# First attention of a gated two-layer block: eight narrow exponentials with a bias and a sum on ScalarE for one of two score banks

## Chip, cores and metric

The kernel runs on one core of a Trainium2 chip. The metric is the time of one execution on the device in microseconds (us); lower is better.

## The reference

The block takes 16 sequences of 64 tokens with 128 features and a context of the same shape. It has four sublayers, each added to the tokens with a tanh gate: a first cross-attention with 16 heads of 64, a mixture of 8 experts, a second cross-attention with one head, and a decoder layer with quantised weights, rotary attention and a second mixture. The change touches the softmax of the first:

```python
scores = jnp.einsum('bhqd,bhkd->bhqk', qh, kh) / np.sqrt(HD).astype(np.float32)
causal = jnp.tril(jnp.ones((s, s), bool))
scores = jnp.where(causal, scores, -jnp.inf)
attn = jax.nn.softmax(scores, axis=-1)
out = jnp.einsum('bhqk,bhkd->bhqd', attn, vh)
```

## The kernel before

The program is written engine by engine: each engine has one queue in an order written out by hand, and semaphores tie them. The first attention is a loop of eight steps, j = 0 to 7, one for each pair of heads (`pair_step` on TensorE, ScalarE and VectorE). A step's work stands in the queues so that the projections of pair j + 1 run beside the softmax of pair j.

In a step, TensorE puts the causal mask and 32 small products (L828, L835) into PSUM banks 0 and 1, one bank for each head of the pair: 128 partitions by 8 groups of 64 keys. Then it multiplies the attention of the pair before with the values (L858), in even steps computes the values of the next two pairs (32 blocks of three 128x256 products, L181 to L183), then projects the queries of the next pair into banks 2 and 3 and the keys into banks 6 and 7 (each bank three 128x512 products, L181 to L183), and transposes the normalised probabilities (L845).

VectorE takes the maximum of each group of bank 0 (L1357, tile `mx`), subtracts it and writes to `prob` (L1359), does the same for bank 1, copies one output bank of the pair before (L1464, `room`), and for each head sums the exponentials (L1365, `den`) and takes the reciprocal (L1367, `rden`). In even steps it then copies two banks of values (L1453, `v_sb`), and in all steps but the last half of the new keys with their bias (L1344, `room`). ScalarE does an exponential of 128x512 for each bank in place (L490, function `exp_half`), other halves of the same copies (L538 values, L543 output, L512 queries, L517 keys), and the upper part of the next weights (L552). GpSimd multiplies the probabilities by the reciprocals (L316).

Beside this, a chunk of the last sublayer's weights is quantised in every two steps: VectorE finds ranges and scales (L1412 to L1440), GpSimd scales (L322), ScalarE rounds (L528, `m_round`), GpSimd subtracts the base (L328), ScalarE clips (L533, `m_floor`), VectorE finishes (L1446).

What stands between the two exponentials of ScalarE differs. In odd steps `m_round` is ahead of the first one, and the copy of the output bank (L543) stands between the two; TensorE's key projection into bank 6 waits for this copy, since it overwrites the bank. In even steps the two exponentials stand together, and the value copies and L543 behind them; TensorE's query projections wait for ScalarE's and VectorE's first value copy. The last step (7) has no projections; TensorE adds up the output projection (L929) there.

TensorE's waits before the mask of the next step: bank 0 and bank 1 each wait for VectorE's subtract of that bank (`a_sub`), which has then read the scores.

Of the kernel before, what the change touches and what calls it, by code (L numbers as in the profile page):

```python
# [19 lines left out]
ALU = mybir.AluOpType  # L20
ACT = mybir.ActivationFunctionType
AX = mybir.AxisListType.X

P = 128
B, S, D = 16, 64, 128
# [5 lines left out]
HP0 = 8  # L31
# [19 lines left out]
def build(nc, cst_d, vec_d, x_d, ctx_d, ctx2_d, w0_d, wo0_d, bias_d, gu0_d, d0_d, wx_d, wl_d, wm_d, out_d):  # L51
    with ExitStack() as ctx:
        def sb(name, shape, dt=F32):
            return ctx.enter_context(nc.sbuf_tensor(name, shape, dt))
# [4 lines left out]
        ps = ctx.enter_context(nc.psum_tensor("ps", [P, 8, 512], F32))  # L59
# [31 lines left out]
        prob = sb("prob", [P, 2, 512])  # L91
        attT = sb("attT", [P, NT, P])
        mx = sb("mx", [P, B])
        den = sb("den", [P, B])
        rden = sb("rden", [P, B])
        room = sb("room", [P, 10, TOK])
# [61 lines left out]
        def bank(n):  # L158
            return ps[:, n, :]
# [4 lines left out]
            "ctx_hi", "ctx_lo", "pool_set", "tanh_done", "dve_set", "hi_set", "lo_set",  # L164
            "dve_step", "ve_ready", "rstd_ready", "nrm_ready", "turned", "xh_ready", "xl_ready",
            "x_new",
            "a_w_h", "a_w_l", "a_proj", "a_act", "a_dve", "a_scores", "a_max", "a_sub", "a_exp", "a_sum", "a_den",
            "a_norm", "a_attT", "a_attT_act", "a_attT_dve", "a_out", "a_out_act", "a_out_dve",
            "y_ready", "x_bias", "x_biased", "y_bias_ps", "y_bias_ready", "biases_in",
            "logits", "g_sub", "g_exp", "gates", "gT", "gT_copied", "row0_ps", "row0", "gates_out", "rows_in0", "rows_in1", "rows_in2", "rows_in3",  # L170
# [19 lines left out]
        def per_group(t, n, w, sl=slice(None)):  # L190

            return t.unsqueeze(2).to_broadcast([P, n, w])
# [24 lines left out]

        def dve_base(j, odd):
            return 2 * j + (2 if odd else 1)

        FIRST, ODD, EVEN, LAST = range(4)
        SPLIT = {FIRST: slice(0, 4 * P), EVEN: slice(0, 4 * P), ODD: slice(0, 2 * P)}
# [250 lines left out]
        def _(sc):  # L473
# [8 lines left out]
            def turn_hi(k, scale=1.0, halves=(0, 1)):  # L482
                for c in halves:
                    sc.wait_ge(s["turned"], 2 * k + c + 1)
                    nc.scalar.activation(xh[:, 512 * c:512 * c + 512], bank(4 + c), ACT.Copy,
                                         scale=scale).then_inc(s["xh_ready"], 1)

            def exp_half(n, c, scale):
                sc.wait_ge(s["a_sub"], n + c + 1)
                nc.scalar.activation(prob[:, c, :], prob[:, c, :], ACT.Exp, scale=scale).then_inc(s["a_exp"], 1)  # L490

            def exps(n, scale):
# [53 lines left out]
            def pair_step(j, kind, slot):  # L546
                n = proj_base(j, slot == 0)
                if kind != LAST:

                    sc.wait_ge(s[f"w0_in{slot}"], 8 * (j + 1 - slot) + 16)  # L550
                    sc.wait_ge(s["a_proj"], n)
                    nc.scalar.activation(w_h[:, SPLIT[kind]], wst[:, slot, SPLIT[kind]],  # L552
                                         ACT.Copy).then_inc(s["a_w_h"], 1)
                if kind != FIRST:
                    attT_copies(j - 1)
                if j % 2:
                    m_round(j // 2)
                exp_half(2 * j, 0, 0.125)
                if kind == ODD or kind == LAST:
                    output_in(j)  # L560
                exp_half(2 * j, 1, 0.125)
                if slot == 1:
                    values_in(n + 1, 2, v_sb[:, 0:2, :, :].rearrange("p t s d -> p (t s d)"))
                    values_in(n + 3, 4, v_sb[:, 4:6, :, :].rearrange("p t s d -> p (t s d)"))
                if kind == EVEN:
                    output_in(j)
                if kind != LAST:
                    q = n + (4 if slot == 1 else 0)
                    queries_in(q + 1, 0, slot)
                    queries_in(q + 2, 1, slot)  # L570
                    keys_in(q + 3, slot)
                if j % 2:
                    m_floor(j // 2)
# [204 lines left out]
        def _(pe):  # L778
# [30 lines left out]
            def scores(n, lhs, rhs, mask, nb, w, in_place=None):  # L809

                for c in range(2):
                    if in_place is not None:
                        in_place(c)

                    pe.wait_ge(s["a_sub"], n + c - 1) if not (isinstance(n, int) and n == 0) else None
                    T.matmul(bank(c), idb[:], mask.unsqueeze(1).to_broadcast([P, nb, w]), start=True, stop=False,
                             skip_group_check=True)
                    for b in range(nb):
                        ins = T.matmul(ps[:, c, w * b:w * b + w], lhs(nb * c + b), rhs(nb * c + b), start=False,  # L819
                                       stop=True, skip_group_check=True)  # L820
                    ins.then_inc(s["a_scores"], 1)

            def head_scores(j, first):

                for h in range(2):
                    if not first:
                        pe.wait_ge(s["a_sub"], 2 * j + h - 1)
                    T.matmul(bank(h), idb[:], caub[:].unsqueeze(1).to_broadcast([P, 8, S]), start=True, stop=False,  # L828
                             skip_group_check=True)
                for t in range(NT):  # L830
                    for b in range(2):
                        o, k = P * t + S * b, context_column(t, b)
                        for h in range(2):
                            r = slice(64 * h, 64 * h + 64)
                            ins = T.matmul(ps[64 * b:64 * b + 64, h, S * t:S * t + S], qT[r, o:o + S],  # L835
                                           kT[r, 0, k:k + S], start=False, stop=True, skip_group_check=True)
                            if (t, b) == (NT - 1, 1):
                                ins.then_inc(s["a_scores"], 1)
# [432 lines left out]
        def _(dve):  # L1271
            V = nc.vector
# [75 lines left out]
            turn_lo(0)  # L1348
            keys_in(4, 0, 3)

            def softmax_in(n, nb, w):

                for c in range(2):
                    dve.wait_ge(s["a_scores"], n + c + 1)
                    sc3 = bank(c).rearrange("p (b k) -> p b k", k=w)
                    m = mx[:, nb * c:nb * c + nb]
                    V.tensor_reduce(m, sc3, AX, ALU.max).then_inc(s["a_max"], 1)  # L1357
                    dve.wait_ge(s["a_max"], n + c + 1)
                    V.tensor_tensor(prob[:, c, :].rearrange("p (b k) -> p b k", k=w), sc3, per_group(m, nb, w),  # L1359
                                    ALU.subtract).then_inc(s["a_sub"], 1)  # L1360

            def softmax_sum(n, c, nb, w):
                dve.wait_ge(s["a_exp"], n + c + 1)
                d = den[:, nb * c:nb * c + nb]
                V.tensor_reduce(d, prob[:, c, :].rearrange("p (b k) -> p b k", k=w), AX, ALU.add).then_inc(s["a_sum"], 1)  # L1365
                dve.wait_ge(s["a_sum"], n + c + 1)
                V.reciprocal(rden[:, nb * c:nb * c + nb], d).then_inc(s["a_den"], 1)  # L1367

            def group_range(w, q, a, b):
# [85 lines left out]
            def pair_step(j, kind, slot):  # L1455
                first, last = kind == FIRST, kind == LAST
                n = proj_base(j, slot == 1)
                if not last:
                    w_lo(j + 2, 1 - slot, SPLIT[kind])
                softmax_in(2 * j, 8, S)  # L1460
                if not first:

                    dve.wait_ge(s["a_out"], 2 * j)
                    V.tensor_copy(of_tiles(big[:, bass.ds(j - 1, 1), :], 1), ps[:, 7:8, :].rearrange(  # L1464
                        "p a (i c) -> p a i c", c=P)).then_inc(s["a_out_dve"], 1)
                softmax_sum(2 * j, 0, 8, S)
                softmax_sum(2 * j, 1, 8, S)
                if slot == 0:
                    values_in(n + 2, 3, v_sb[:, 2:4, :, :].rearrange("p t s d -> p (t s d)"))
# [480 lines left out]
```

## Time and profile before

| what | value |
|---|---|
| median of 3 runs | 474.58 us (471.75 to 476.33) |
| the profiled execution, its own time | 474.69 us |
| its span | 472.9 us |
| TensorE busy | 388.4 us, 82% of the span |
| VectorE busy | 332.8 us, 70% |
| ScalarE busy | 204.0 us, 43% |
| GpSimd busy | 188.3 us, 40% |

The profiled execution took 474.69 us, 1.8 us more than its span. In the profile PE is TensorE, PEld its weight load, DVE VectorE, ACT ScalarE, POOL GpSimd, SP the queue that starts transfers. In a row, `ps` is PSUM. A bracket at the end of a timeline row is how long the engine sat idle before the instruction, and which instruction ended that. Some rows merge neighbouring instructions of one kind (x2), so their time is that of both. The eight steps of the first attention lie between 19 us and 109 us of the span.

### The profile page before, as it was taken

Reading aid. Unit: us, or ns where it says so; the run is one execution under the profiler, and the core shown is the slowest. Engines: PE = TensorE matmul, PEld = TensorE weight load, DVE = VectorE, ACT = ScalarE, POOL = GpSimd, SP = SyncE. Lnnn points to the kernel's source line nnn. Section 1 sums busy time; section 2 is a strip of 40 time slices with the busy share of each in tenths; the row PEclk is TensorE's granted clock in tenths of the full one; section 3 lists DMA queues with packets and bytes.
Section 4 is the critical chain, followed back from the end, with each engine's and each line's share of the span. In section 5 each row is a group of like instructions: output and inputs, shape, how many; then the busy total and the mean of one; then the engine's idle time right before and its main releaser. Section 6 shows DMA issues by size and latency. Waiting matters only on the chain.

```text
span 472.9 us, 8651 instructions
## 1 busy us (share of the span) xinstructions
PE 388.4 (82%) x3394; PEld 323.4 (68%) x3394; DVE 332.8 (70%) x758; ACT 204.0 (43%) x364; POOL 188.3 (40%) x184
## 2 busy tenths in 40 slices
PE   1888788889869799972736889989899999999993
PEld 1666566779737687851515777679688778878882
DVE  6479897998747574678897866773767888844435
ACT  3246566547443333341090533341643554644430
POOL 2023344144425566523076055557107534740122
PEclk9998998999978999996756989999899999999998
DMA  8401120101423324000000000012000000000001
GB/s 329 165 24 60 27 63 24 42 2 40 184 81 144 111 95 96 1 0 1 0 0 1 0 1 2 0 60 98 0 2 3 0 1 1 0 2 0 1 2 44
DMA packets 6376, 20.23 MB, mean 43 GB/s; under 512 B 953, under 2 KB 1209, under 8 KB 6081
## 3 DMA queue, kind: packets, MB, share of 16 engines
q1 hardware_dynamic: 6336, 19.70, 12.2%
q8 instruction: 26, 0.43, 0.4%
q14 instruction: 14, 0.11, 0.1%
HBM read 19.13 MB, written 0.56 MB: 42 GB/s over the span
## 4 chain that ended last, share of the span: by engine, by line
PE 49%; DVE 29%; POOL 10%; issue 6%; ACT 5%; DMA 1%; DVEq 0%; POOLq 0%; ACTq 0%
PE ps L1239 9%; PE ps L187 6%; PE ps L188 5%; PE ps L181 4%; PE ps L183 3%; PE ps L819 3%; PE ps L182 3%; PE ps L959 3%; PE ps L929 3%; POOL stg L322 2%; DVE den L1365 2%; PE ps L1014 2%; PE ps L845 2%; DVE mx L1357 2%; DVE prob L1359 2%
## 5 line engine op out<-in xcount | busy, mean ns | idle before, releaser
L1239 PEld LDWEIGHTS ps<-q1s,hid 128*128 128x128 f32 (+1 forms) x512 | 63.8, 190 | 9.0 <-issue 4.5
L1239 PE MATMUL ps<-q1s,hid 128*128 128x128 f32 (+1 forms) x512 | 66.5, 277 | 1.3 <-DVE hid L1769 1.3
L1782 DVE SCALAR_TENSOR_TENSOR hid<-ps,msc,act 128x512 f32<-128x512 f32 x56 | 41.8, 748 | 31.9 <-PE ps L1239 26.0
L761 ACT ACTIVATE act<-ps,msc 128x512 f32<-128x512 f32 x56 | 38.2, 687 | 54.6 <-PE ps L188 52.9
L187 PE MATMUL ps<-xh,w13T 128*128 128x512 f32 x112 | 49.9, 445 | 2.7 <-DVE hid L1782 0.9
L445 POOL TENSOR_TENSOR room<-room,hid 128x512 f32<-128x512 f32 x16 | 20.9, 1305 | 68.0 <-DVE hid L1769 67.7
L188 PE MATMUL ps<-xl,w13T 128*128 128x512 f32 x112 | 44.9, 401 | 0.0
L316 POOL TENSOR_TENSOR prob<-prob,rden 128x512 f32<-128x512 f32 x24 | 24.7, 1046 | 44.5 <-DVE rden L1367 44.5
L371 POOL TENSOR_TENSOR hid<-hid,room 128x512 f32<-128x512 f32 x22 | 29.3, 1335 | 28.6 <-DVE hid L1591 16.3
L1591 DVE TENSOR_TENSOR hid<-act,ps 128x512 f32<-128x512 f32 x22 | 15.1, 684 | 24.9 <-ACT act L634 24.9
L420 POOL TENSOR_TENSOR qbd<-q1s,q2s 128x512 f32<-128x512 f32 x16 | 20.4, 1278 | 28.1 <-DVE q2s L1684 27.4
L490 ACT ACTIVATE prob<-prob 128x512 f32<-128x512 f32 x26 | 16.3, 626 | 34.3 <-DVE prob L1359 34.3
L1357 DVE TENSOR_REDUCE mx<-ps 128x8 f32<-128x512 f32 (+1 forms) x26 | 17.8, 686 | 13.0 <-PE ps L819 11.6
L187 PEld LDWEIGHTS ps<-xh,w13T 128*128 128x128 f32 x112 | 21.6, 193 | 7.8 <-ACT act L761 2.4
L1014 PEld LDWEIGHTS ps<-room,hid 128*128 128x128 f32 x176 | 23.5, 198 | 3.6 <-POOL hid L371 1.9
L322 POOL TENSOR_TENSOR stg<-stg,m_recip 128x896 f32<-128x896 f32 x8 | 13.8, 1726 | 29.8 <-DVE m_lo L1440 29.7
L1014 PE MATMUL ps<-room,hid 128*128 (+1 forms) x176 | 24.2, 283 | 1.0 <-POOL hid L371 1.0
L187 PE MATMUL ps<-xh,wqT 128*128 128x512 f32 x16 | 9.0, 564 | 19.4 <-ACT st L677 10.5
L181 PE MATMUL ps<-xh,gu_h 128*128 128x512 f32 x44 | 20.2, 459 | 5.3 <-DVE gu_l L1585 5.3
L634 ACT ACTIVATE act<-ps 128x512 f32<-128x512 f32 x22 | 12.7, 593 | 27.3 <-PE ps L183 27.3
L787 PE MATMUL ps<-cst,nrm 128*128 128x128 f32 x40 | 8.0, 341 | 20.0 <-DVE nrm L1308 10.2
L188 PEld LDWEIGHTS ps<-xl,w13T 128*128 128x128 f32 x112 | 21.8, 194 | 2.6
(254 smaller groups left out, 1035.3 us busy)
## 6 DMA issues: line engine op xcount, KB each, us to landing
room<-gates_dram SPq DMA_DIRECT2D x10, 512.0 KB, 4.9
stg<-wm_dram SPq DMA_DIRECT2D x8, 448.0 KB, 5.0
wst<-w_dram SPq DMA_DIRECT2D x8, 257.0 KB, 4.7
st<-wm_dram SPq DMA_DIRECT2D x4, 448.0 KB, 4.9
st<-wl_dram SPq DMA_DIRECT2D x1, 1280.0 KB, 9.0
room<-gu_dram SPq DMA_DIRECT2D x1, 1152.0 KB, 6.5
cT<-ctx_dram SPq DMA_DIRECT2D x2, 512.0 KB, 5.6
room<-d_dram SPq DMA_DIRECT2D x1, 704.0 KB, 7.7
```

What stands on the lines that cost most here:

```text
L181: nc.tensor.matmul(out, a_h, b_h, start=start, stop=False, skip_group_check=True)
L187: nc.tensor.matmul(out, a, b_h, start=True, stop=False, skip_group_check=True)
L188: return nc.tensor.matmul(out, a, b_l, start=False, stop=True, skip_group_check=True)
L316: nc.gpsimd.tensor_tensor(pr, pr, per_group(rden[:, nb * c:nb * (c + 1)], nb, w), ALU.mult).then_inc(s["a_norm"], 1)
L322: nc.gpsimd.tensor_tensor(home(n), home(n), per_group(qm["recip"][:, n % 2, :], MT, P), ALU.mult).then_inc(s["m_scaled"], 1)
L371: nc.gpsimd.tensor_tensor(hid[:, c, :], hid1[:, c, :], rows[:, slot, 512 * c:512 * c + 512], ALU.mult).then_inc(s["f_hid"], 1)
L445: nc.gpsimd.tensor_tensor(macc[:, t, :], macc[:, t, :], hid1[:, c, :].rearrange("p (t d) -> p t d", d=D), ALU.add).then_inc(s["m_acc"], 1)
L761: nc.scalar.activation(act[:, c, :], bank(c), ACT.Silu, scale=msc[:, g:g + 1]).then_inc(s["m_act"], 1)
L1014: ins = T.matmul(ps[:, 6 + c, P * t:P * t + P], hid[:, c, P * t:P * t + P], d, start=(first and t == 0), stop=last, skip_group_check=True)
L1239: ins = T.matmul(ps[:, 6 + c, P * t:P * t + P], hid[r, c, P * t:P * t + P], w2T[r, m, :], start=(m == lo and t == 0), stop=(m == hi), skip ...
L1357: V.tensor_reduce(m, sc3, AX, ALU.max).then_inc(s["a_max"], 1)
L1782: V.scalar_tensor_tensor(hid[:, c, :], bank(2 + c), msc[:, g:g + 1], act[:, c, :], ALU.mult, ALU.mult).then_inc(s["m_up"], 1)
```

## The change

For bank 0 of each step, VectorE no longer subtracts and no longer sums. It takes the maximum and multiplies the 128x8 maxima by -0.125 into a new tile `ntop` (`top_in`). ScalarE then reads the scores from PSUM in eight exponentials of 128x64, each with its column of `ntop` as bias and the scale 0.125, and each with its sum written to a column of `den` (`exp_groups`). VectorE's reciprocal for bank 0 waits for these. Bank 1 is as before. Since only bank 1 counts on `a_sub` and `a_sum` now, a function `sub_count` gives the counts, and TensorE's mask into bank 0 waits for `a_exp`. The second attention and the last sublayer's attention keep their form.

```diff
+        def sub_count(n, c):
+
+            return n // 2 + 1 if n < 2 * HP0 else n + c + 1 - HP0
...
+            def exp_groups(j):
+
+                sc.wait_ge(s["a_top"], j + 1)
+                for b in range(8):
+                    g = slice(S * b, S * b + S)
+                    ins = nc.scalar.activation(prob[:, 0, g], ps[:, 0, g], ACT.Exp, scale=0.125, bias=ntop[:, b:b + 1],
+                                               accum_out=den[:, b:b + 1])
+                ins.then_inc(s["a_exp"], 1)
+
             def exp_half(n, c, scale):
-                sc.wait_ge(s["a_sub"], n + c + 1)
+                sc.wait_ge(s["a_sub"], sub_count(n, c))
...
-                exp_half(2 * j, 0, 0.125)
+                exp_groups(j)
                 if kind == ODD or kind == LAST:
                     output_in(j)
                 exp_half(2 * j, 1, 0.125)
...
                 for h in range(2):
                     if not first:
-                        pe.wait_ge(s["a_sub"], 2 * j + h - 1)
+                        pe.wait_ge(s["a_sub" if h else "a_exp"], j if h else 2 * j - 1)
...
+            def top_in(j):
+
+                dve.wait_ge(s["a_scores"], 2 * j + 1)
+                m = mx[:, 0:8]
+                V.tensor_reduce(m, bank(0).rearrange("p (b k) -> p b k", k=S), AX, ALU.max).then_inc(s["a_max"], 1)
+                dve.wait_ge(s["a_max"], 2 * j + 1)
+                V.tensor_scalar(ntop[:], m, -0.125, None, ALU.mult).then_inc(s["a_top"], 1)
...
-                softmax_in(2 * j, 8, S)
+                top_in(j)
+                softmax_half(2 * j, 1, 8, S)
...
-                softmax_sum(2 * j, 0, 8, S)
+                dve.wait_ge(s["a_exp"], 2 * j + 1)
+                V.reciprocal(rden[:, 0:8], den[:, 0:8]).then_inc(s["a_den"], 1)
                 softmax_sum(2 * j, 1, 8, S)
```

`softmax_half` is the body of the old `softmax_in` for one bank.

ScalarE's queue in an odd step, before (`stg` is the quantised chunk, `prob` the probabilities, `room` the output bank's copy, `qbd` the queries):

```order
L528 ACTIVATE stg<-stg,magic 128x896
L490 ACTIVATE prob<-prob 128x512
L543 ACTIVATE room<-ps 128x4x128
L490 ACTIVATE prob<-prob 128x512
L512 ACTIVATE qbd<-ps,wst 128x512 x2
L517 ACTIVATE room<-ps,wst 128x512
```

and after, from the exponentials on, up to the attention copy:

```order
L498 ACTIVATE prob,den<-ps,ntop 128x64 x8
L557 ACTIVATE room<-ps 128x4x128
L504 ACTIVATE prob<-prob 128x512
L526 ACTIVATE qbd<-ps,wst 128x512 x2
L531 ACTIVATE room<-ps,wst 128x512
L547 ACTIVATE stg<-stg 128x896
```

One activation became eight, ahead of the copy of the output bank. The rest keeps its order.

VectorE's queue of an odd step from the first maximum to the key copy, before (`mx` maxima, `den` sums, `rden` reciprocals):

```order
L1357 TENSOR_REDUCE mx<-ps 128x8
L1359 TENSOR_TENSOR prob<-ps,mx 128x512
L1357 TENSOR_REDUCE mx<-ps 128x8
L1359 TENSOR_TENSOR prob<-ps,mx 128x512
L1464 COPY room<-ps 128x4x128
L1365 TENSOR_REDUCE den<-prob 128x8
L1367 RECIPROCAL rden<-den 128x8
L1365 TENSOR_REDUCE den<-prob 128x8
L1367 RECIPROCAL rden<-den 128x8
L1344 TENSOR_SCALAR room<-ps,wst 128x512
```

and after, from the small product behind the first maximum:

```order
L1386 TENSOR_SCALAR ntop<-mx 128x8
L1370 TENSOR_REDUCE mx<-ps 128x8
L1372 TENSOR_TENSOR prob<-ps,mx 128x512
L1491 COPY room<-ps 128x4x128
L1494 RECIPROCAL rden<-den 128x8
L1391 TENSOR_REDUCE den<-prob 128x8
L1393 RECIPROCAL rden<-den 128x8
L1358 TENSOR_SCALAR room<-ps,wst 128x512
```

A subtract and a sum of 128x512 are gone from VectorE, and a product of 128x8 has come. Even steps differ in the same way, with the two value copies behind the last reciprocal.

## Rows read from the trace of the kernel before

**Rows 1.** The page, section 4: shares of the chain that ended last, by engine.

```profile
PE 49%; DVE 29%; POOL 10%; issue 6%; ACT 5%; DMA 1%; DVEq 0%; POOLq 0%; ACTq 0%
```

**Rows 2.** Timeline, step 2 (even): start us, us, engine, line, operation [idle before <-releaser].

```profile
43.83 0.69 DVE L1357 TENSOR_REDUCE mx<-ps 128x8 f32<-128x512 f32 x1 [0.20 <-PE ps L835]
44.56 0.69 DVE L1359 TENSOR_TENSOR prob<-ps,mx 128x512 f32<-128x512 f32 x1
...
45.28 0.63 ACT L490 ACTIVATE prob<-prob 128x512 f32<-128x512 f32 x1 [2.80 <-DVE prob L1359]
...
46.61 0.63 ACT L490 ACTIVATE prob<-prob 128x512 f32<-128x512 f32 x1 [0.69 <-DVE prob L1359]
...
48.59 0.20 DVE L1367 RECIPROCAL rden<-den 128x8 f32<-128x8 f32 x1
48.71 1.24 DVE L1453 COPY v_sb<-ps 128x512 f32<-128x512 f32 x2
...
49.40 0.50 PE L181 MATMUL ps<-xh,w_h 128*128 128x512 f32 x1 [0.66 <-DVE v_sb L1453]
```

**Rows 3.** Timeline, step 0 (first).

```profile
20.87 0.69 DVE L1357 TENSOR_REDUCE mx<-ps 128x8 f32<-128x512 f32 x1 [1.22 <-PE ps L835]
...
25.15 1.24 DVE L1453 COPY v_sb<-ps 128x512 f32<-128x512 f32 x2
```

**Rows 4.** Timeline, step 3 (odd).

```profile
57.21 1.04 ACT L528 ACTIVATE stg<-stg,magic 128x896 f32<-128x896 f32 x1 [3.87 <-POOL stg L322]
...
58.16 0.61 ACT L490 ACTIVATE prob<-prob 128x512 f32<-128x512 f32 x1
...
58.68 0.57 ACT L543 ACTIVATE room<-ps 128x512 f32<-128x512 f32 x1
...
59.31 0.50 PE L181 MATMUL ps<-ch,w_h 128*128 128x512 f32 x1 [1.10 <-ACT room L543]
...
61.02 0.75 DVE L1344 TENSOR_SCALAR room<-ps,wst 128x512 f32<-128x512 f32 x1 [0.29 <-PE ps L183]
```

**Rows 5.** Timeline, step 5 (odd).

```profile
80.19 0.79 PE L181 MATMUL ps<-ch,w_h 128*128 128x512 f32 x1 [1.95 <-ACT room L543]
...
83.16 0.75 DVE L1344 TENSOR_SCALAR room<-ps,wst 128x512 f32<-128x512 f32 x1 [1.54 <-PE ps L183]
```

**Rows 6.** Timeline, step 7 (last).

```profile
101.10 0.61 ACT L490 ACTIVATE prob<-prob 128x512 f32<-128x512 f32 x1
...
102.91 2.05 POOL L316 TENSOR_TENSOR prob<-prob,rden 128x512 f32<-128x512 f32 x2
...
104.01 1.06 PE L845 MATMUL ps<-cst,prob 128*128 128x128 f32 x4 [1.91 <-POOL prob L316]
```

**Rows 7.** ScalarE's groups by form over the span: busy us, mean ns of one | idle before.

```profile
L593 ACT ACTIVATE st<-st,magic,q_recip 128x128 f32<-128x128 f32 x20 | 7.9, 482 | 0.0
...
L485 ACT ACTIVATE xh<-ps 128x512 fp32r<-128x512 f32 x6 | 3.6, 597 | 6.5 <-PE ps L787 6.5
...
L485 ACT ACTIVATE xh<-ps,vec 128x512 fp32r<-128x512 f32 x4 | 2.8, 688 | 13.7 <-PE ps L787 13.7
...
L619 ACT ACTIVATE gp<-gp 128x64 f32<-128x64 f32 x1 | 0.3, 257 | 2.9 <-DVE gp L1559 2.9
...
L478 ACT ACTIVATE tg<-vec 128x4 f32<-128x4 f32 x1 | 0.2, 190 | 0.0
```

**Rows 8.** Timeline of ScalarE: sixteen activations of 128x128 in a row.

```profile
109.48 6.26 ACT L593 ACTIVATE st<-st,magic,q_recip 128x128 f32<-128x128 f32 x16
```

**Rows 9.** Timeline of VectorE: one small operation.

```profile
53.80 0.17 DVE L1427 TENSOR_SCALAR m_scale<-m_scale 128x7 f32<-128x7 f32 x1
```

**Rows 10.** Busy time by stretch of 2 us; PEclk is the granted clock of TensorE.

```profile
core 0: us, PE busy (x) PEld busy (x) DVE busy (x) ACT busy (x) POOL busy (x), PEclk, DMA share, GB/s
58.00:60.00 2.00, 0.90 (x4) 0.60 (x4) 1.89 (x5) 2.00 (x5) 1.67 (x2) 1.00 0.00 0
80.00:82.00 2.00, 1.81 (x4) 1.49 (x5) 1.47 (x4) 1.94 (x5) 2.00 (x3) 0.55 0.00 0
```

More of the change, by code:

```diff
@@ L93, in build @@
         mx = sb("mx", [P, B])
+        ntop = sb("ntop", [P, 8])
         den = sb("den", [P, B])
@@ L166, in build @@
             "x_new",
-            "a_w_h", "a_w_l", "a_proj", "a_act", "a_dve", "a_scores", "a_max", "a_sub", "a_exp", "a_sum", "a_den",
+            "a_w_h", "a_w_l", "a_proj", "a_act", "a_dve", "a_scores", "a_max", "a_top", "a_sub", "a_exp", "a_sum", "a_den",
             "a_norm", "a_attT", "a_attT_act", "a_attT_dve", "a_out", "a_out_act", "a_out_dve",
@@ L813, in scores @@
                         in_place(c)
-                    pe.wait_ge(s["a_sub"], n + c - 1) if not (isinstance(n, int) and n == 0) else None
+                    pe.wait_ge(s["a_sub"], sub_count(n, c) - 2)
                     T.matmul(bank(c), idb[:], mask.unsqueeze(1).to_broadcast([P, nb, w]), start=True, stop=False,
@@ L1349, in _, with softmax_half @@
             keys_in(4, 0, 3)
+            def softmax_half(n, c, nb, w):
+                dve.wait_ge(s["a_scores"], n + c + 1)
+                sc3 = bank(c).rearrange("p (b k) -> p b k", k=w)
+                m = mx[:, nb * c:nb * c + nb]
+                V.tensor_reduce(m, sc3, AX, ALU.max).then_inc(s["a_max"], 1)
+                dve.wait_ge(s["a_max"], n + c + 1)
+                V.tensor_tensor(prob[:, c, :].rearrange("p (b k) -> p b k", k=w), sc3, per_group(m, nb, w),
+                                ALU.subtract).then_inc(s["a_sub"], 1)
             def softmax_in(n, nb, w):
                 for c in range(2):
[L1354 to L1360, printed above, removed]
+                    softmax_half(n, c, nb, w)
+            def top_in(j):
[4 more added lines that the diff above has]
+                V.tensor_scalar(ntop[:], m, -0.125, None, ALU.mult).then_inc(s["a_top"], 1)
             def softmax_sum(n, c, nb, w):
@@ L1365, in softmax_sum @@
                 V.tensor_reduce(d, prob[:, c, :].rearrange("p (b k) -> p b k", k=w), AX, ALU.add).then_inc(s["a_sum"], 1)
-                dve.wait_ge(s["a_sum"], n + c + 1)
+                dve.wait_ge(s["a_sum"], sub_count(n, c))
                 V.reciprocal(rden[:, nb * c:nb * c + nb], d).then_inc(s["a_den"], 1)
```

## The prediction

> **What bounds the kernel now.** I read the page first, then the chain of waits over the eight steps, then the timeline of one step of each kind, then ScalarE's groups by form for prices. The chain that ended last runs 49% on TensorE and 29% on VectorE, 5% on ScalarE [rows 1]. That share says little about one stage, so the steps have to be read one by one: which wait ends last there.
>
> In an even step the chain goes through VectorE. Its first maximum starts at 43.83, and maxima, subtracts, the output copy, sums and reciprocals follow one another until the first value copy at 48.71; only when that copy is done does TensorE start the second query bank, at 49.40, after 0.66 of waiting on it [rows 2]. ScalarE has room: it idled 2.80 ahead of the first exponential and 0.69 ahead of the second [rows 2]. Step 0 is alike: 20.87 to 25.15 [rows 3].
>
> In an odd step the chain goes through ScalarE. The rounding of the weight chunk, which waited for GpSimd, ends at 57.21 + 1.04 = 58.25; then come the exponential of bank 0 and the output copy (58.68), back to back, and TensorE's first key projection, which had sat idle 1.10, starts at 59.31 [rows 4]. In step 5 it sat 1.95 [rows 5]. VectorE's key copy follows at 61.02, and had itself been idle 0.29 [rows 4]. So VectorE has nothing to gain there: it is not late, and what is taken from it doesn't let ScalarE start sooner. In the last step ScalarE's exponential at 101.10 is followed by GpSimd's products at 102.91, for which TensorE waits 1.91 [rows 6].
>
> **The price of the block of eight.** No row shows an exponential of this form. The nearest is an exponential of 128x64 without a pointer bias, 257 ns [rows 7]. A pointer operand adds 688 - 597 = 91 [rows 7], which makes 348. Sixteen activations in a row took 6.26 us [rows 8] at a mean of 482 ns each [rows 7], so they start (6.26 - 0.482)/15 = 0.385 us apart and overlap by 97 ns; 348 - 97 = 251 ns for one group. The sum that is written out has no row at all. Two bounds: nothing, if it goes with the stream, or a small instruction of its own; the smallest of ScalarE's costs 190 [rows 7]. I take the second, because a sum is complete only after the last element, and eight go to eight columns: 251 + 190 = 441 ns a group, 8 x 0.441 = 3.53 us. Lower end: 257 - 97 = 160 ns, with bias and sum free, 1.28 us. Upper end: nothing overlaps, 348 + 190 = 538 ns, 4.30 us.
>
> The Trainium skill, "ScalarE: Activation LUTs", section "What ACT_TABLE_LOAD costs", gives about 280 ns plus 0.833 ns an element for an activation with a pointer bias, and an overlap of about 93 ns. Taken alone that is 333 - 93 = 240 ns a group and a block of 1.92 us, and the sum below would be 3.5 us in place of 16.35. The trace agrees with its price of a pointer and of the overlap (91 and 97 ns); no row here shows what the written sum adds. "VectorE: DVE Perf Modes", section "Two Vector instructions with no wait between them", says of VectorE that an operation which also writes its accumulator is two instructions. It speaks of the other engine, and no row here shows it for either.
>
> **Part by part.** All of this is late against the row of before.
>
> Even steps (2, 4, 6). VectorE: maximum 43.83 to 44.52, the small product from 44.56 (where the subtract stood) with 0.17 [rows 2, 9], to 44.73. ScalarE starts 0.03 later, as it does now behind the subtract that ends at 45.25 [rows 2]: 44.76 + 3.53 = 48.29. VectorE needs 44.73 + 0.69 + 0.69 + 0.68 for the maximum and subtract of bank 1 and the output copy, about 46.8, which the block hides; it then waits. The exponential of bank 1 ends at 48.29 + 0.63 = 48.92, the sum (0.69) at 49.64, the reciprocal (0.20) at 49.87, and the value copy starts 0.08 ahead of that (now 48.79 against 48.71), at 49.79. Now 48.71: +1.08. The removed subtract and sum are thus spent on waiting. Three steps: +3.24. Queued behind the block on ScalarE are its own value copies, late by 48.29 - 46.61 = 1.7, and TensorE's first query bank with them; that is done before 49.79 + 0.6, so the second bank still sets the step.
>
> Step 0. The same 5.96 us from first maximum to value copy, without an output copy to hide: 20.87 + 5.96 = 26.83 against 25.15 [rows 3]: +1.68.
>
> Odd steps (1, 3, 5). The block starts where the exponential does now, 58.16, behind the rounding, and the output copy 3.53 later in place of 58.68 - 58.16 = 0.52 [rows 4]. Everything behind it (key projections, key copy, weights' split, next maxima) is late by 3.53 - 0.52 = 3.01. The exponential of bank 1, its sum, its normalisation and the transposes are late by the same or less. Three steps: +9.03.
>
> Step 7. The block ends at 101.10 + 3.53 = 104.63, the reciprocal at 104.86, GpSimd starts at 104.94 in place of 102.91 [rows 6]: +2.0 for the first transposes. The second half goes through output copy, exponential, sum and reciprocal: GpSimd's second product would start at about 106.8, where now it starts at 102.91 + 1.02 = 103.93, +2.9, of which TensorE's output projection in between takes some. I take +2.4.
>
> Sum: 1.68 + 3.24 + 9.03 + 2.4 = 16.35 us. Each step moves one for one with the block, so 1 us of block is 8 us of time.
>
> TensorE's mask waits for exponentials and subtract of the step before, which end some microseconds ahead of it: nothing. No transfer is moved.
>
> **The clock.** In step 3, after a wait of 1.10, six key matmuls and the hand-over to VectorE took 61.02 - 59.31 = 1.71; in step 5, after 1.95, they took 83.16 - 80.19 = 2.97 [rows 4, 5], since the granted clock was 0.55 of full, near its lower level of 1.2 GHz, where it had been 1.00 [rows 10]. So a fall costs 1.26 us. With waits of 4 to 5 us in odd steps, step 3 will pay too, step 0 likely (its wait grows by 1.7), and the even steps perhaps: I take 2.6 new falls, +3.3.
>
> Total: 16.35 + 3.3 = 19.65; 474.69 + 19.65 = 494.3. The profiled execution stands within 0.1 us of the median of the runs shown (474.58), so no correction.
>
> **Rivals.**
> Cheap block: the sum goes with the stream, 251 ns a group, block 2.01. The sum is 16.35 - 8 x 1.52 = 4.2; the wait of step 3 is then 1.10 + 1.49 = 2.6, so it still pays 1.26. 480.2. For it: no row shows a second instruction. Against it: the sum must be written somewhere.
> Not slower: VectorE's relief wins. If the bias is free too and the block takes 1.28, even steps gain 3.53 - 1.28 - 1.08 = 1.17 each, step 0 gains 0.57, odd steps lose 0.76 each and the last 0.15: -1.65, 473.0. It decides below a block of 3.53 - 16.35/8 = 1.49 us, 186 ns a group. Against it: a pointer operand costs 91 ns on this engine [rows 7].
> Clock falls in every step: the forecast's sum plus 6 to 8 falls (7.6 to 10), and part of it with a block near 4.3 us: 499 to 505. For it: each step's wait becomes longer than the 1.95 of step 5. Against: in even steps TensorE's wait is split by one query bank.
>
> **How the numbers follow.** Forecast (a written sum of its own, some falls): 0.68. Cheap block: 0.14, about half of it within 1%. Not slower: 0.04. Many falls or a dear block: 0.14. A measurement of this kernel can tell about 1% from no change, so 469.9 to 479.4 counts as the same: faster 0.02, same 0.10, slower 0.88. The range reaches down to 482, a block of 2.3 us with one fall, and up to 503, a block at its upper end with five falls (22.5 + 6.3 = 28.8).
>
> **What would show it.** Right: the first of the eight starts 0.9 us behind the first maximum; the value copy starts 6.0 us behind it in even steps; TensorE waits 4 us or more for the output copy in odd steps; VectorE waits for `den`; PEclk near 0.5 behind those waits. Wrong: a block under 2.5 us or over 4.3; VectorE busy up to the value copy; an odd step that is late by less than the block, which would mean something else had been ending it.

## The result, and the profile after

| | median us | runs |
|---|---|---|
| before | 473.41 (471.75 to 476.33) | 4 |
| changed | 484.68 (482.81 to 487.73) | 4 |

The changed kernel takes 1.0242 times as long, with a 95% interval of 1.0206 to 1.0278: 11.3 us slower by the medians. The forecast was 494.3, the range 482 to 503. The profiled execution took 484.6, 9.9 more than that of before. The direction and the places were as forecast. The forecast loss of 19.65 us is nearly twice the measured one.

The shares of the chain that ended last, for [rows 1]:

```profile
PE 45%; DVE 29%; ACT 9%; POOL 9%; issue 6%; DMA 1%; DVEq 0%; POOLq 0%; ACTq 0%
```

ScalarE has gone from 5% to 9% of it, TensorE from 49% to 45%.

The timeline of the changed kernel, in step 2 (even, for [rows 2]), step 3 (odd, for [rows 4]) and step 7 (for [rows 6]); start and duration in us, a bracket for the idle time before:

```profile
46.83 0.69 DVE L1384 TENSOR_REDUCE mx<-ps 128x8 f32<-128x512 f32 x1
47.55 0.17 DVE L1386 TENSOR_SCALAR ntop<-mx 128x8 f32<-128x8 f32 x1
...
47.75 0.31 ACT L498 ACTIVATE prob<-ps,ntop 128x64 f32<-128x64 f32 x1 [2.34 <-DVE ntop L1386]
...
50.08 0.67 ACT L504 ACTIVATE prob<-prob 128x512 f32<-128x512 f32 x1
...
50.26 0.20 DVE L1494 RECIPROCAL rden<-den 128x8 f32<-128x8 f32 x1 [0.62 <-ACT prob L498]
...
51.28 0.50 PE L182 MATMUL ps<-xh,w_h 128*128 128x512 f32 x1 [0.55 <-ACT v_sb L552]
...
51.62 1.24 DVE L1479 COPY v_sb<-ps 128x512 f32<-128x512 f32 x2
...
58.30 1.79 POOL L327 TENSOR_TENSOR stg<-stg,m_recip 128x896 f32<-128x896 f32 x1 [5.48 <-DVE m_lo L1466]
...
59.19 0.94 DVE L1386 TENSOR_SCALAR ntop<-mx 128x8 f32<-128x8 f32 x1
...
61.08 0.29 ACT L498 ACTIVATE prob<-ps,ntop 128x64 f32<-128x64 f32 x1
...
61.27 0.19 ACT L498 ACTIVATION_READ_ACCUMULATOR prob<-ps,ntop 128x1 f32 x1
...
61.37 0.30 ACT L498 ACTIVATE prob<-ps,ntop 128x64 f32<-128x64 f32 x1
61.56 0.20 ACT L498 ACTIVATION_READ_ACCUMULATOR prob<-ps,ntop 128x1 f32 x1
...
63.29 0.24 ACT L498 ACTIVATION_READ_ACCUMULATOR prob<-ps,ntop 128x1 f32 x1
63.39 0.63 ACT L557 ACTIVATE room<-ps 128x512 f32<-128x512 f32 x1
...
63.86 0.67 ACT L504 ACTIVATE prob<-prob 128x512 f32<-128x512 f32 x1
...
64.07 0.80 PE L182 MATMUL ps<-ch,w_h 128*128 128x512 f32 x1 [3.79 <-ACT room L557]
...
67.04 0.75 DVE L1358 TENSOR_SCALAR room<-ps,wst 128x512 f32<-128x512 f32 x1 [1.55 <-PE ps L184]
...
108.80 0.29 ACT L498 ACTIVATE prob<-ps,ntop 128x64 f32<-128x64 f32 x1
...
112.66 0.66 PE L859 MATMUL ps<-cst,prob 128*128 128x128 f32 x4 [1.50 <-POOL prob L321]
...
116.69 2.38 POOL L352 TENSOR_TENSOR cl<-cT,ch 128x1024 fp32r<-128x1024 f32 x1 [2.37 <-ACT ch L599]
...
116.90 2.21 DVE L1420 TENSOR_SCALAR q_base<-q_base 128x20 f32<-128x20 f32 x1
```

Step 2: the small product is over 0.89 us behind the start of the maximum, and ScalarE's block starts there (47.75). The next activation, for bank 1, starts at 50.08: the block holds ScalarE for 2.33 us, not 3.53. VectorE waits 0.62 for it. The first value copy comes 4.79 us behind the first maximum (51.62 - 46.83), where it was 4.88 (48.71 - 43.83). TensorE waits for ScalarE's value copy now.

Step 3: the block starts at 61.08 behind the rounding, as before. The output copy starts at 63.39, 2.31 later, where it was 0.52. TensorE has waited 3.79 for it and then needs 67.04 - 64.07 = 2.97 us for the six key matmuls and the hand-over, against 1.71 before, and the same as in [rows 5].

ScalarE's groups by form, for [rows 7] (busy us, mean ns of one, idle before):

```profile
L498 ACT ACTIVATE prob<-ps,ntop 128x64 f32<-128x64 f32 x64 | 19.0, 321 | 9.9 <-DVE ntop L1386 9.9
L498 ACT ACTIVATION_READ_ACCUMULATOR prob<-ps,ntop 128x1 f32 x64 | 13.7, 215 | 0.0
```

Each exponential is followed by a second instruction that writes its sum. It reads 215 ns in the mean, but it starts while the exponential still runs, and the next exponential starts while it runs: at 61.08, 61.27, 61.37, 61.56. So a group takes 61.37 - 61.08 = 0.29 us; e1 below shows that the written sum adds about 0.09 of it.

The stretches of 2 us around the wait of step 3 (busy time of PE, PEld, DVE, ACT, POOL, then the granted clock), for [rows 10]:

```profile
core 0: us, PE busy (x) PEld busy (x) DVE busy (x) ACT busy (x) POOL busy (x), PEclk, DMA share, GB/s
60.00:62.00 2.00, 0.27 (x2) 0.00 (x0) 1.97 (x4) 1.87 (x8) 0.85 (x2) 1.00 0.00 0
62.00:64.00 2.00, 0.00 (x0) 0.00 (x0) 0.24 (x2) 2.00 (x13) 1.09 (x2) 0.68 0.00 0
64.00:66.00 2.00, 1.93 (x5) 1.55 (x6) 0.89 (x2) 1.93 (x5) 1.32 (x2) 0.50 0.00 0
66.00:68.00 2.00, 2.00 (x9) 1.70 (x8) 0.96 (x2) 1.91 (x4) 0.61 (x1) 0.50 0.00 0
```

TensorE is idle from about 60.3 to 64.1, and its granted clock is 0.50 for the matmuls behind it, its lower level of 1.2 GHz, where it was 1.00 in step 3 before.

Step by step, from the first maximum of VectorE in one step to that in the next (the starts of its reduction into `mx`, read from the two timelines):

| step | 0 | 1 | 2 | 3 | 4 | 5 | 6 |
|---|---|---|---|---|---|---|---|
| before | 13.32 | 9.64 | 11.72 | 9.19 | 11.70 | 10.44 | 11.38 |
| changed | 13.82 | 12.29 | 11.64 | 12.28 | 11.63 | 12.28 | 11.30 |
| difference | +0.50 | +2.65 | -0.08 | +3.09 | -0.07 | +1.84 | -0.08 |

From the maximum of step 7 to the matmul that spreads the first expert's gate it is 144.8 - 105.96 = 38.84 against 135.2 - 98.26 = 36.94: +1.90. The table and this make 9.75; the changed execution reached its first maximum 0.15 earlier (20.72 against 20.87), which leaves 9.6 of the 9.9 us.

### The profile page after: what moved, and what is told of

Its sections match the earlier page's. It is cut to its first block, busy times and chain, and to the rows that moved or that the text cites. A ratio compares the mean times of both kernels' runs of the same rounds, so it can differ in the third digit from the quotient of the medians.

```text
span 482.8 us, 8763 instructions
## 1 busy us (share of the span) xinstructions
PE 392.0 (81%) x3394; PEld 325.7 (67%) x3394; DVE 328.6 (68%) x750; ACT 218.9 (45%) x484; POOL 188.4 (39%) x184
## 4 chain that ended last, share of the span: by engine, by line
PE 45%; DVE 29%; ACT 9%; POOL 9%; issue 6%; DMA 1%; DVEq 0%; POOLq 0%; ACTq 0%
PE ps L1253 8%; PE ps L188 6%; PE ps L189 5%; ACT prob L498 4%; PE ps L182 4%; PE ps L184 3%; PE ps L183 3%; PE ps L833 3%; PE ps L973 3%; POOL stg L327 2%; PE ps L1028 2%; DVE den L1391 2%; DVE q1s L1712 1%; DVE qB L1472 1%; POOL hid L376 1%
## 5 line engine op out<-in xcount | busy, mean ns | idle before, releaser
L188 PE MATMUL ps<-xh,wqT 128*128 128x512 f32 x16 | 9.0, 560 | 19.3 <-ACT st L691 10.4
L315 POOL TENSOR_TENSOR rs<-ve,half 128x4 f32<-128x4 f32 x12 | 12.3, 1030 | 29.1 <-DVE ve L1313 14.8
L498 ACT ACTIVATE prob<-ps,ntop 128x64 f32<-128x64 f32 x64 | 19.0, 321 | 9.9 <-DVE ntop L1386 9.9
```

Of the source, the lines that this page charges most:

```text
L188: nc.tensor.matmul(out, a, b_h, start=True, stop=False, skip_group_check=True)
L498: ins = nc.scalar.activation(prob[:, 0, g], ps[:, 0, g], ACT.Exp, scale=0.125, bias=ntop[:, b:b + 1], accum_out=den[:, b:b + 1])
```

## The experiments

The theory: ScalarE's block, 2.31 us where 0.52 stood, sets the odd steps and the last one, since TensorE's key projection and the softmax of bank 1 queue behind it; in even steps it comes out even with the work taken from VectorE; and the clock of TensorE falls behind the longer waits. Rivals: each step pays alike for the block; the clock is hidden or is all of it; the eight starts cost, not the sums. With each group of runs the kernel before was timed again, and its median there is given. The changed kernel was not timed again. Differences to it are differences to its 484.68 above, and since the median of before moved between 473.02 and 474.16 from group to group, they are uncertain by about 1 us.

**e1_no_sum.** The exponentials write no sum, VectorE sums bank 0 as before.

```diff
-                    ins = nc.scalar.activation(prob[:, 0, g], ps[:, 0, g], ACT.Exp, scale=0.125, bias=ntop[:, b:b + 1],
-                                               accum_out=den[:, b:b + 1])
+                    ins = nc.scalar.activation(prob[:, 0, g], ps[:, 0, g], ACT.Exp, scale=0.125, bias=ntop[:, b:b + 1])
...
-                dve.wait_ge(s["a_exp"], 2 * j + 1)
-                V.reciprocal(rden[:, 0:8], den[:, 0:8]).then_inc(s["a_den"], 1)
+                softmax_sum(2 * j, 0, 8, S)
```

> Changed kernel, but the eight exponentials write no sum; VectorE sums bank 0 as before. Theory (the length of ScalarE's block sets the steps, and each written sum is an instruction that adds 0.093 us): the block shrinks from 2.31 to about 1.57 us; odd steps and the last gain 0.74 each, even steps and step 0 about 0.4 to 0.5, since VectorE's sum comes back there: 4.7 us faster than the changed kernel, about 480. Rival (the written sums cost nothing, the eight starts do): within 1 us of the changed kernel's 484.7.

Measured: 479.34 (before 473.02), ratio 1.0118, interval 1.0058 to 1.0177: 5.3 us less than the changed kernel, where 4.7 was expected. ScalarE's timeline in step 4:

```profile
68.93 1.75 ACT L498 ACTIVATE prob<-ps,ntop 128x64 f32<-128x64 f32 x8 [2.82 <-DVE ntop L1385]
70.51 0.68 ACT L503 ACTIVATE prob<-prob 128x512 f32<-128x512 f32 x1
```

The block is 70.51 - 68.93 = 1.58 us: 0.198 a group, so the written sum is worth 0.291 - 0.198 = 0.093 us a group. Odd steps 1 and 3 are 11.65 and 11.56 long (12.29 and 12.28 with the sums), step 5 10.61, even ones 11.17 (11.63). The rival, that sums are free, falls. But the sums are the smaller part: the block is 1.79 us longer than the one exponential of before, 0.73 for the eight sums and 1.06 for eight exponentials in place of one. Step 5 gained more than 0.7, because the clock fell later there: it was 1.00 from 84.0 to 85.0, while the first key matmuls ran, and 0.50 only from 85.5 on.

**e2_even_only and e3_odd_only.** The change in steps 0, 2, 4, 6 alone, and in 1, 3, 5, 7 alone.

```diff
-                exp_groups(j)
+                exp_groups(j) if grouped(j) else exp_half(2 * j, 0, 0.125)
...
-                top_in(j)
+                top_in(j) if grouped(j) else softmax_half(2 * j, 0, 8, S)
```

> The change in steps 0, 2, 4, 6 only, the old form in 1, 3, 5, 7. Theory: step 0 costs 0.5, each even step gains 0.08: +0.3, so 473.5 to 474.5, no difference to before. Rival (each step pays alike for the block): +5 us or more, 478 to 479.

> The change in steps 1, 3, 5, 7 only. Theory: all of the loss but 0.3 us is here: +9.5 to +11, about 484. Rival (each step pays alike): +5 to +6, about 479.

Measured: even only 474.67, ratio 1.0043 (1.0009 to 1.0077); odd only 483.38, ratio 1.0214 (1.0164 to 1.0264); before 473.02. Even only has step 0 at 13.82 and even steps at 11.64, 11.63 and 11.30, as in the changed kernel, and its odd steps at 9.18, 9.19 and 9.18, none longer. Odd only has 12.28, 11.48 and 12.32, and even steps at 11.70, 11.69 and 11.38, as before. Of the 12.0 us that the two add up to by medians, 10.4 are in the odd steps and the last. That each step pays alike is out. Even only came out 1.65 us above the kernel before, with an interval of 0.4 to 3.6 us, where 0.3 was expected. It is a small loss, still well under the 5 us of the rival.

The odd steps of this kernel have the form of before, and show something of the clock. In step 1 TensorE waits as long as in the kernel before (1.95 there), but keeps its clock (first a row and a stretch of this kernel, then the same of the kernel before; columns as above):

```profile
38.23 0.50 PE L182 MATMUL ps<-ch,w_h 128*128 128x512 f32 x1 [1.96 <-ACT room L563]
40.00:42.00 2.00, 1.66 (x10) 1.00 (x10) 2.00 (x3) 2.00 (x4) 0.95 (x1) 1.00 0.01 4
```

```profile
37.94 0.50 PE L181 MATMUL ps<-ch,w_h 128*128 128x512 f32 x1 [1.95 <-ACT room L543]
40.00:42.00 2.00, 2.00 (x9) 1.42 (x8) 2.00 (x4) 2.00 (x5) 0.65 (x1) 0.50 0.00 0
```

So an odd step in the old form is 9.18 long with the clock at 1.00, and the 9.64 and 10.44 of the kernel before are steps in which it fell.

**e4_after_warm.** The changed kernel, with matmuls that only keep TensorE at work ahead of its wait in odd steps.

```diff
+                if odd:
+                    for _ in range(14):
+                        T.matmul(bank(4), w_h[:, 0:P], xh[:, 0:512], start=True, stop=True, skip_group_check=True)
                 if kind != FIRST:
                     pe.wait_ge(s["a_out_act"], j)
```

> Changed kernel, with 14 matmuls of 128x512 on TensorE (result not used, bank 4) ahead of its wait for the output copy in steps 1, 3, 5; they take about 3.3 us and fit in the wait of 3.79. Theory (part of the loss is the lower clock behind these waits, 1.26 us each): the granted clock stays at 1.00 there, each of the three steps is 1.26 shorter: 3.8 us faster than the changed kernel, about 481. Rival (the lower clock is hidden, VectorE's queue sets the steps): within 1 us of 484.7.

Measured: 481.87 (before 473.02), ratio 1.0177 (1.0127 to 1.0227), 2.8 us less than the changed kernel, where 3.8 was expected. TensorE's timeline in step 3, and three stretches (columns as above):

```profile
60.72 3.44 PE L909 MATMUL ps<-xh,w_h 128*128 128x512 f32 x14
64.00 0.40 PE L182 MATMUL ps<-ch,w_h 128*128 128x512 f32 x1
```

```profile
26.00:28.00 2.00, 2.00 (x6) 1.55 (x5) 1.10 (x2) 0.93 (x2) 0.09 (x1) 0.50 0.00 0
62.00:64.00 2.00, 2.00 (x11) 1.58 (x10) 0.20 (x1) 2.00 (x10) 1.09 (x2) 1.00 0.00 0
64.00:66.00 2.00, 2.00 (x11) 1.44 (x9) 1.29 (x3) 2.00 (x5) 1.32 (x2) 1.00 0.00 0
```

The fourteen end where the key projection starts, the clock stays at 1.00, and steps 1, 3 and 5 are 11.03, 11.23 and 11.04 long in place of 12.28: 3.5 us in all. So the clock is not hidden. The profiled execution gave 1.5 of that back in step 0 (15.35 in place of 13.82), where these matmuls don't stand and its clock fell to 0.50 (26 to 28); the medians gained less than the three steps did. Why it fell there stays open.

**e5_after_copy_early and e6_before_copy_early.** ScalarE's output copy ahead of the rounding, in the changed kernel and in the one before.

```diff
+                if kind == ODD or kind == LAST:
+                    output_in(j)
                 if j % 2:
                     m_round(j // 2)
                 exp_groups(j)
-                if kind == ODD or kind == LAST:
-                    output_in(j)
```

> Changed kernel, with ScalarE's output copy in odd steps and the last moved ahead of the rounding of the weight chunk, so that TensorE's key projection no longer waits for the block. Theory (most of the loss comes from this copy's place behind the block): the key copy of VectorE comes 2 us earlier, and the next step's scores are then held by the normalised probabilities of bank 1, 1.0 us earlier with a lower clock and 2.0 without: three steps at -1.0 to -2.0 and -0.5 in the last: 3.5 to 6.5 us faster than the changed kernel, 478 to 481, still slower than before. Rival (the block's own exponentials hold everything): within 1 us of 484.7.

> The kernel before with the same move of the output copy. Theory: in odd steps VectorE's key copy had been idle only 0.29 for it, and then the reciprocal of bank 1 is next: -0.3 in three steps, and some falls of the clock go: 1 to 3 us faster than before, 470 to 472. Rival (the move costs, since the first exponential is no longer at once behind the rounding): no faster.

Measured: changed and early 481.57, ratio 1.0163 (1.0132 to 1.0195); before and early 473.21, ratio 0.9989 (0.9967 to 1.0012), with before at 473.63. The first gains 3.1 us on the changed kernel, a little less than expected; odd steps are 11.65, 11.44 and 11.01. Its timeline in step 3:

```profile
64.33 0.66 PE L859 MATMUL ps<-cst,prob 128*128 128x128 f32 x4 [1.89 <-POOL prob L321]
...
65.57 1.12 PE L859 MATMUL ps<-cst,prob 128*128 128x128 f32 x4 [0.58 <-POOL prob L321]
...
69.29 0.69 DVE L1384 TENSOR_REDUCE mx<-ps 128x8 f32<-128x512 f32 x1 [1.23 <-PE ps L849]
```

TensorE's wait has moved from the output copy to the normalised probabilities of bank 0 (1.89) and bank 1 (0.58), the clock falls there all the same (0.50 from 66 to 68), and the next maximum waits 1.23 for scores at the lower clock. So the place of the copy was a part of the loss, 0.6 to 1.3 us a step, and the rest hangs on the block itself.

The second was expected to gain 1 to 3 us and gained nothing that can be measured. Its odd steps are shorter, 8.75 each where before had 9.64, 9.19 and 10.44, but its profile shows a fall of the clock later, in the first matmuls of the first mixture (first this kernel, then the one before in the same work; columns as above):

```profile
122.00:124.00 2.00, 2.00 (x9) 1.66 (x8) 0.73 (x2) 0.60 (x1) 0.09 (x1) 0.61 0.93 379
124.00:126.00 2.00, 2.00 (x10) 1.81 (x9) 0.00 (x0) 0.00 (x0) 1.08 (x2) 0.50 0.04 14
```

```profile
126.00:128.00 2.00, 2.00 (x12) 1.37 (x11) 0.69 (x1) 0.60 (x1) 0.26 (x1) 1.00 0.85 347
128.00:130.00 2.00, 2.00 (x13) 1.60 (x12) 0.89 (x4) 0.22 (x2) 0.91 (x2) 1.00 0.03 11
```

There the stretch from the last maximum to the gate matmul is 38.4 us against 36.94. That is one execution, whose span was 470.7 against 472.9; why the medians differ by only 0.4 stays open. The later fall is not this kernel's alone. From VectorE's second addition to the tokens (`x_tok`) to the gate matmul, before, the changed kernel, e2, e3, e4 and e9 take 14.2 us in their profiles, e5 takes 14.6, and e1, e6, e7, e8, e10, e11 and e12, with the clock at 0.50 there, take 15.4 to 15.7.

**e7_row_max and e8_row_max_copy_early.** What even steps are worth: the kernel before, first attention, with one maximum for a row of a bank (128x1) in place of 8. Within a row any constant may be subtracted, so the result is the same as long as no group lies so far below the bank's maximum that its exponentials vanish. VectorE no longer subtracts, and ScalarE's one exponential of 128x512 takes the maximum as its bias.

```diff
+                V.tensor_reduce(mx[:, c:c + 1], bank(c), AX, ALU.max).then_inc(s["a_max"], 1)
...
+                V.tensor_scalar(ntop[:, c:c + 1], mx[:, c:c + 1], -0.125, None, ALU.mult).then_inc(s["a_top"], 1)
...
+                nc.scalar.activation(prob[:, c, :], bank(c), ACT.Exp, scale=0.125,
+                                     bias=ntop[:, c:c + 1]).then_inc(s["a_exp"], 1)
```

> The kernel before, first attention with one maximum for a row of a bank (128x1) in place of one for each of the 8 groups: one exponential of 128x512 from PSUM for each bank with a pointer bias, no subtract on VectorE, sums on VectorE as before. Theory (even steps hang on VectorE's queue, odd ones on ScalarE's behind the rounding): an even step gains 2 x (0.61 - 0.17) = 0.9, step 0 too, odd steps nothing: 3.5 us faster than before, about 469.5. Rival (odd steps gain alike, for the work that leaves VectorE): 7 us faster.

> The two together. Theory: 3.5 + 1 us, and a clock that falls less often: 4.5 to 6 us faster than before, 467 to 469. Rival: the gains don't add, no faster than the better of the two.

Measured, with before at 473.63: row maximum 471.07, ratio 0.9937 (0.9919 to 0.9956); with the copy early 469.69, ratio 0.9915 (0.9887 to 0.9943). Even steps are 10.63, 10.62 and 10.29 long, 1.1 shorter each, and step 0 12.27, 1.05 shorter; the odd step that kept its clock is not shorter (9.24). The steps are as the theory had them. The medians gained less, 2.6 us where 3.5 was expected; in the profile step 1 has a fall of the clock (10.51 for 9.64), and the later fall of e6 is there too. With the copy early the gain is 3.9 us where 4.5 to 6 was expected, and its interval overlaps that of the row maximum alone, so these runs don't show that the early copy adds anything.

**e9_before_both_copies and e10_row_max_both_copies.** The output copy early, and in even steps VectorE's first value copy ahead of its sum of bank 1.

```diff
                 softmax_sum(2 * j, 0, 8, S)
+                if slot == 0:
+                    values_in(n + 2, 3, v_sb[:, 2:4, :, :].rearrange("p t s d -> p (t s d)"))
                 softmax_sum(2 * j, 1, 8, S)
```

> The kernel before with the output copy early, as above, and in even steps VectorE's first value copy moved ahead of its sum of bank 1, with nothing taken from the softmax. Theory (an even step hangs on when VectorE comes to the value copy): the copy starts 0.8 us earlier, where TensorE's first query bank ends and TensorE sets the step: -0.8 in three even steps and -0.2 in step 0 against the kernel before, with 1 us or less from the output copy: 2.5 to 3.5 us faster than before, about 470.5. Rival (the sum and normalisation of bank 1, now later by 0.6, take over): no faster than before.

> One maximum for a row, output copy early, and the value copy early as well. Theory: with the subtracts gone the value copy already comes when TensorE's first query bank ends, so the move adds 0.1 us a step or nothing: within 1 us of the 469.7 of the version without it. Rival: the gains add, another 2.5 us.

Measured, with before at 473.21: the kernel before with both moves 469.91, ratio 0.993 (0.9904 to 0.9956); with the row maximum as well 469.75, ratio 0.9922 (0.9896 to 0.9948). Even steps of the first are 10.92, 10.91 and 10.57, 0.8 shorter each. Its timeline in step 2:

```profile
42.46 0.69 DVE L1357 TENSOR_REDUCE mx<-ps 128x8 f32<-128x512 f32 x1
...
46.55 0.64 DVE L1453 COPY v_sb<-ps 128x512 f32<-128x512 f32 x1
```

The copy starts 4.09 behind the maximum, where it was 4.88, and the step is shorter by that 0.8. So an even step hangs on when VectorE comes to that copy, not on how much softmax it does: the move of one line gives most of what the row maximum gives (0.8 of 1.1), and with both the steps are 1.2 shorter, so the two hardly add. This is the version to keep, since its softmax is as it was.

**e11_after_short_product and e12_before_short_product.** In step 7 of the changed kernel one of VectorE's small products took 2.21 us at 116.90, under GpSimd's product of 128x1024 from 116.69 to 119.07; its like of 128x20 just before took 0.18. In both kernels GpSimd's product is cut to 8 of its 1024 columns, so these kernels leave out the rest of the low part of the context.

```diff
-            nc.gpsimd.tensor_tensor(cl[:], cT[:], ch[:].bitcast(F32), ALU.subtract).then_inc(s["ctx_lo"], 1)
+            nc.gpsimd.tensor_tensor(cl[:, 0:8], cT[:, 0:8], ch[:, 0:8].bitcast(F32), ALU.subtract).then_inc(s["ctx_lo"], 1)
```

> Changed kernel; GpSimd's product that makes the low part of the context for the second attention (128x1024, 2.38 us, SBUF to SBUF) is cut to 128x8, so that 1016 of 1024 columns of the low part are left out of the output. Theory (in the changed kernel the delay of step 7 moves VectorE's small operations on quantisation scales under this product, and one of them, of 128x20, took 2.21 in place of 0.18, while GpSimd ran): the 2.03 us go, TensorE's 0.81 of waiting too, and the stretch from the last maximum to the second residual shrinks from 24.64 to 23 or 23.8: 0.8 to 1.9 us faster than the changed kernel, 483 to 484. Rival (the long operation is an artefact or hidden): the stretch stays at 24.6.

> The kernel before with the same cut. Theory: there the product runs at 108.4 to 110.8 beside VectorE's clips, of which six take 2.27 us in both kernels, after the small operations have ended: stretch from the last maximum to the second residual unchanged at 22.75, time of before within 0.5 us. Rival (the product delays VectorE in both alike): as much faster as the changed kernel gets.

Measured, with before at 474.16: changed 484.36, ratio 1.0217 (1.0189 to 1.0245); before 473.88, ratio 0.999 (0.9971 to 1.0008). The timeline of the changed kernel with the cut:

```profile
116.68 0.23 POOL L352 TENSOR_TENSOR cl<-cT,ch 128x8 fp32r<-128x8 f32 x1 [2.37 <-ACT ch L599]
...
116.89 0.18 DVE L1420 TENSOR_SCALAR q_base<-q_base 128x20 f32<-128x20 f32 x1
...
120.54 0.75 DVE L1540 SCALAR_TENSOR_TENSOR x_tok<-ps,tg,x_tok 128x512 f32<-128x512 f32 x1
```

The small product is back at 0.18, and the first residual (VectorE's first addition to the tokens, `x_tok`) starts at 120.54 in place of 122.36. The second starts 23.00 us behind the last maximum, against 24.64: 1.64 of the last step's loss was this stall, and in the kernel before the stretch is 22.69 with the cut and 22.75 without. The whole time moved by 0.3 us, where 0.8 to 1.9 was expected; against the kernel before timed beside each it is 10.2 us slower in place of 11.3, and the intervals overlap, so these runs don't show a gain. In this profile TensorE's clock fell later, to 0.51 from 134 to 136, where it had stayed at 1.00 in the changed kernel. The profile of before with the cut has such a fall too (0.50 from 124 to 126), though there the cut gained nothing, so the fall need not be an answer to the gain.

## Why the prediction was right in direction and too large in size

**What bounds each kind of step: right.** Odd steps hang on ScalarE behind the rounding, even ones on VectorE's queue. e2 and e3 show the first, e9 the second.

**The price of the block: wrong, and the cause of nearly all the error.** The step was "I take the second, because a sum is complete only after the last element": 251 ns for the exponential and 190 for the sum, 3.53 us. The instruction for the sum is there, and its row does read 190 to 240 ns, but it overlaps with its neighbours like any other of ScalarE's: it adds 93 ns, and the exponential 198 (e1), 291 together. I had the overlap of 97 ns from the same rows and applied it to one of the two instructions; that is 97 of the 150 ns too much in a group. The other 53 are the exponential, 198 for the 251 that I had put together from rows of other activations. The block is 2.31, 1.22 less, and at 8 us of time for 1 us of block that is 9.8 of the 16.35. By its own sign ("a block under 2.5 us") this price was wrong. In even steps the value copy then came 4.8 behind the first maximum, not 6.0.

**The terms with that block put in.** Step 0: 1.68 - 1.22 = 0.46, measured 0.50. An even step: 1.08 - 1.22 = -0.14, measured -0.07 to -0.08. An odd step: 2.31 - 0.52 = 1.79, measured 1.84 in step 5, where the clock was at its lower level before and after. The last: 2.4 - 1.22 = 1.2, measured 1.9, and the mechanism was another. VectorE's queue behind the second sum carried the delay on, until the scales of the quantisation fell under GpSimd's product, which cost 1.64 (e11). Without that stall the stretch to the second residual is 0.25 longer than in the kernel before (23.00 against 22.75), less than the 1.2. The transposes of step 7 run at a clock of 1.00 in the changed kernel (112 to 116) and of 0.53 in the one before (104 to 106); what this took off was not tested.

**The clock: right in kind, 1.1 us too much, and the count partly luck.** I took 2.6 new falls at 1.26, 3.3 us. Beyond 1.79, odd steps lost 0.86, 1.30 and 0.05: 2.2 us. Step 3 paid a full fall as forecast; step 0 and the even steps paid none. e4 shows the price, 1.05 to 1.25 a step, and that a part of it had been paid in steps 1 and 5 before. That part is the luck of the profiled execution: behind the same wait, steps 1 and 5 of e2 and step 5 of e12 kept the clock at 1.00 and were 9.18 long. Against such a step each odd step of the changed kernel is 3.1 longer, 1.79 for the block and 1.3 for the clock.

**The sum.** 0.5 - 0.2 + 3 x 1.79 + 1.9 + 2.2 = 9.8, against 9.75 by the table and the last stretch, and 9.9 for the profiled executions. The 11.3 of the medians is more because the profiled execution of before stood 1.3 above the median of before, and that of the changed kernel at its own. The forecast with the measured block would have been 6.6 + 3.3 = 9.9 as well, but that it fits so closely is luck: the clock was 1.1 too large, the last step 0.7 and the even steps 0.2 too small.

**The rivals.** The cheap block (251 ns a group, 480.2 us) was in truth nearer than the forecast in price (2.01 against the measured 2.31 and the forecast 3.53), but not in reason: the sum is an instruction, and costs. Not slower would have needed 186 ns a group; even without any written sum it is 198. That the clock would fall in every step did not happen.

## What to carry to other kernels

Price an instruction by the distance from its start to the next one's start, not by its row: eight short activations with a written sum cost ScalarE 2.31 us where the rows add up to 4.3, and one long one costs 0.52. Work that is moved from a busy engine to an idle one pays only where the busy one ends the wait; here one step in two had the idle engine on the path, behind a rounding, with a copy that TensorE needed queued behind it. And before work is taken from an engine, look whether the item that others wait for can be moved up in its queue: two such moves together gave 0.7% (e9), of which the output copy's alone gave nothing that can be measured (e6), and the change cost 2.4%.

## What the runs showed of the hardware

An activation that also writes a sum is two instructions on ScalarE, ACTIVATE and ACTIVATION_READ_ACCUMULATOR; the second costs 93 ns in a row of eight. The first, 128x64 from PSUM with a pointer bias, starts every 198 ns (e1), less than the 251 ns that I had from rows of other shapes. The Trainium skill, "ScalarE: Activation LUTs", section "What ACT_TABLE_LOAD costs", led to an estimate of 333 - 93 = 240 ns. The measurement decides: 198.

A small VectorE product from SBUF to SBUF was held while GpSimd ran one: 2.21 us in place of 0.18, and gone when GpSimd's product was cut (e11). In odd steps the new product of 128x8 took 0.94 in place of 0.17, and ended at 60.13, when GpSimd's at 58.30 for 1.79 had ended; the maximum between them, from PSUM, was not held. This is what the Trainium skill says in "SBUF — State Buffer", section "Who interferes with whom": a VectorE operation in a mode that uses the port pair shared with GpSimd blocks against GpSimd for the whole instruction, and `tensor_reduce` never does. The trace agrees with both halves, though no row tells in which mode an operation ran. Not every `tensor_scalar` was held. In the kernel before, six clips started while GpSimd's product ran, and took the 2.27 us that they also take in the changed kernel, where GpSimd is idle beside them:

```profile
108.44 2.36 POOL L347 TENSOR_TENSOR cl<-cT,ch 128x1024 fp32r<-128x1024 f32 x1 [3.48 <-ACT ch L585]
...
110.00 2.27 DVE L1401 TENSOR_SCALAR st<-st,q_lo,q_hi 128x128 f32<-128x128 f32 x6 [0.26 <-ACT st L593]
```

In the odd steps the hold cost nothing, since ScalarE's rounding ended later than that.

TensorE's clock went to its lower level behind all three waits of 3.79 or 3.80 us in the first attention of the changed kernel, and not behind one of 1.10 in the kernel before. Behind a wait of 1.95 or 1.96 it did both: it fell in steps 1 and 5 of the kernel before and in step 1 of e12, and stayed at 1.00 in steps 1 and 5 of e2 and in step 5 of e12. In step 0, where the work is the same, it fell in e4 and not in the changed kernel. So a fall or its absence in one profile is not yet a property of the kernel, and in several profiles a gain of a microsecond in one place stood beside a fall in another (e6, e11).
